# First attention: scores and weighings in pairs of steps, copies behind the third exponential

## The edit

In a quad TensorE used to take scores and weighings in turn: scores 1, weighing 2 of the quad before, scores 2, weighing 3, scores 3, weighing 0 of this quad, scores 0 of the next quad, weighing 1. Now it takes scores 1 and 2, the projections of queries and keys (odd quads), weighings 2 and 3 of the quad before, the projection of half of the values (first quad), scores 3 and scores 0 of the next quad, weighings 0 and 1. ScalarE used to make the high parts of the projections ahead of a quad's second exponential and the copy of the outputs ahead of the third; now both stand ahead of the fourth. The matmuls, their shapes and all tiles are the same.

```diff
--- before.py
+++ after.py
@@ -554,33 +554,33 @@
                     for g in range(QUADS):
                         group, n = QUADS * b + g, 2 * b + g // 2 + 2
                         batch = (b + 1) % BATCH
-                        for i in range(3):
+                        for i in range(2):
                             pe.wait_ge(exp_done, 4 * group + i + 2)
                             scores(g, i + 1)
-
-                            if g % 2 == 1 and i == 0:
-                                if g == 1:
-                                    pe.wait_ge(v_free, n)
-                                else:
-                                    pe.wait_ge(proj_lo, 2 * n - 1)
-                                fill("q0", g // 2, bass.ds(batch * W, W))
-                                pe.wait_ge(turn_free, group + 1)
-                                if g == 1:
-                                    pe.wait_ge(ctx_split, b + 2)
-                                fill("k0", g // 2, None)
-                            if i < 2:
-                                weigh(group - 1, (g - 1) % QUADS, i + 2)
+                        if g % 2 == 1:
+                            if g == 1:
+                                pe.wait_ge(v_free, n)
                             else:
-                                weigh(group, g, 0)
-                            if g == 0 and i == 1:
                                 pe.wait_ge(proj_lo, 2 * n - 1)
-                                pe.wait_ge(v_free, n - 1)
-                                fill_values(1)
+                            fill("q0", g // 2, bass.ds(batch * W, W))
+                            pe.wait_ge(turn_free, group + 1)
+                            if g == 1:
+                                pe.wait_ge(ctx_split, b + 2)
+                            fill("k0", g // 2, None)
+                        for i in range(2):
+                            weigh(group - 1, (g - 1) % QUADS, i + 2)
+                        if g == 0:
+                            pe.wait_ge(proj_lo, 2 * n - 1)
+                            pe.wait_ge(v_free, n - 1)
+                            fill_values(1)
+                        pe.wait_ge(exp_done, 4 * group + 4)
+                        scores(g, 3)
                         if g % 2:
                             pe.wait_ge(slots_in[1 - g // 2], 16 * COPIES * (b + 1 + g // 2))
                         pe.wait_ge(exp_done, 4 * group + 5)
                         scores((g + 1) % QUADS, 0)
-                        weigh(group, g, 1)
+                        for i in range(2):
+                            weigh(group, g, i)
                         if g % 2:
                             pe.wait_ge(proj_lo, 2 * n + 2)
                         else:
@@ -626,9 +626,9 @@
                     for g in range(QUADS):
                         group, par = QUADS * b + g, g % 2
                         for i in range(KT):
-                            if i == 1 and g % 2 == 1:
-                                high(2 * b + g // 2 + 2, g // 2)
-                            if i == 2:
+                            if i == 3:
+                                if g % 2 == 1:
+                                    high(2 * b + g // 2 + 2, g // 2)
                                 copy_outputs(group - 1, 1 - par)
                             act.wait_ge(score_done, 4 * group + i + 1)
                             act.wait_ge(pv_done, 4 * group + i + 1)
```

## The program it belongs to

```python
q = _nan_clean(proj(hs, Wq, bq, S))
k = _nan_clean(proj(at, Wk, bk, T))
v = _nan_clean(proj(at, Wv, bv, T))
scores = jnp.einsum('bhsd,bhtd->bhst', q, k) / scale
scores = jnp.clip(scores, -50.0, 50.0)
...
scores = jnp.where(attend, scores, -10000.0)
scores = jnp.clip(scores, -50.0, 50.0)
probs = jax.nn.softmax(scores, axis=-1)
...
ctx = jnp.einsum('bhst,bhtd->bhsd', probs, v)
```

## The kernel as it stood

| | |
|---|---|
| time, median of 3 runs | 1159.79 us (1156.76 to 1160.38) |
| profiled execution, span | 1179.8 us |
| TensorE matmul busy in the span | 987.9 us (84%) |
| TensorE weight load busy | 638.4 us (54%) |
| VectorE busy | 802.3 us (68%) |
| ScalarE busy | 718.2 us (61%) |
| GpSimd busy | 546.8 us (46%) |
| first attention's exponentials (L635), 64 of them | 63.3 us busy, 1024 ns each |
| first attention's clips (L485), 64 of them | 80.0 us busy, 1260 ns each |

### Profiler output for the unedited kernel

The page is one execution under the profiler, slowest core; times in us unless marked ns, Lnnn a source line. Parts: engine busy times, 40 slices in busy tenths (PEclk is TensorE's granted clock), DMA queues, the critical chain, the costliest instruction groups (busy, mean ns, idle before and its releaser), DMA issues. The chain is left out here.

```text
span 1179.8 us, 24007 instructions
## 1 busy us (share of the span) xinstructions
PE 987.9 (84%) x8372; PEld 638.4 (54%) x8372; DVE 802.3 (68%) x1245; ACT 718.2 (61%) x1188; POOL 546.8 (46%) x607
## 2 busy tenths in 40 slices
PE   3799962789999998678449999999999996579994
PEld 3355541579999997456302333333333334368993
DVE  5222246348888874688989898898889833537875
ACT  3476724126777761356539898888888884315870
POOL 5477734500000005344167788878878885430005
PEclk9899986889999998799759999999999999689997
DMA  5766772415777752110000000000000000234883
GB/s 202 205 184 182 184 256 67 139 41 172 229 228 229 219 180 72 36 36 1 1 0 2 2 2 1 2 2 2 1 1 2 2 2 27 78 119 138 270 260 117
DMA packets 81917, 114.72 MB, mean 97 GB/s; under 512 B 9520, under 2 KB 52144, under 8 KB 81456
## 3 DMA queue, kind: packets, MB, share of 16 engines
q1 hardware_dynamic: 78192, 105.30, 29.8%
q0 software_dynamic: 3072, 8.39, 2.2%
q10 hardware_dynamic: 576, 0.01, 0.0%
HBM read 87.45 MB, written 26.21 MB: 96 GB/s over the span
## 5 line engine op out<-in xcount | busy, mean ns | idle before, releaser
L1790 ACT ACTIVATE exps<-score,k_scale 128x512 f32<-128x512 f32 x512 | 313.8, 688 | 34.6 <-PE score L1633 29.7
L1805 DVE TENSOR_REDUCE most_a<-look 128x2 f32<-128x1024 f32 x256 | 304.6, 1222 | 37.2 <-PE look L1596 29.5
L1762 POOL TENSOR_SCALAR rounded_a<-exps 128x1024 f16<-128x1024 f32 x172 | 180.1, 1047 | 47.3 <-ACT exps L1790 37.5
L1633 PE MATMUL score<-q_now_a,ki_stack 64*128 64x512 bf16 x512 | 159.4, 385 | 5.5 <-ACT exps L1790 5.5
L998 POOL DMA_INDIRECT xn_f<-expert_rows_out,place_f x16 | 15.9, 994 | 319.4 <-DMA expert_rows_out<-rows_out_f 315.1
L1596 PE MATMUL look<-k_stack,q_stack 64*128 64x512 bf16 x512 | 147.1, 403 | 14.2 <-DVE most_a L1805 9.5
L1645 PE MATMUL out<-exps,sum_col_a 128*32 128x256 f32 x2048 | 157.1, 386 | 0.6 <-ACT exps L1790 0.6
L1151 DVE TENSOR_TENSOR weights_lo_f<-weights_raw_f,weights_hi_f 128x768 fp32r<-128x768 f32 x113 | 108.2, 958 | 0.2
L485 POOL TENSOR_SCALAR probs<-probs,exp_max_now,exp_min 128x1024 f32<-128x1024 f32 x64 | 80.0, 1260 | 42.5 <-ACT probs L635 42.5
L1762 POOL TENSOR_SCALAR rows<-exps 128x1024 f16<-128x1024 f32 x84 | 88.0, 1047 | 19.7 <-ACT exps L1790 15.0
L1101 ACT ACTIVATE weights_hi_f<-weights_raw_f 128x768 fp32r<-128x768 f32 x113 | 94.7, 838 | 0.0
(11 more groups left out here) (338 smaller groups left out, 2416.8 us busy)
## 6 DMA issues: line engine op xcount, KB each, us to landing
weights_raw_f<-in_gu_f SPq DMA_DIRECT2D x125, 256.0 KB
weights_raw_f<-in_d_f SPq DMA_DIRECT2D x125, 128.0 KB
keys<-flat_k_halves SPq DMA_DIRECT2D x40, 256.0 KB, 4.7
rows_in_f<-expert_rows_in SPq DMA_DIRECT2D x34, 256.0 KB, 3.3
expert_rows_out<-rows_out_f SPq DMA_DIRECT2D x32, 256.0 KB, 3.2
flat_k_halves<-flat_k SPq DMA_DIRECT2D x20, 256.0 KB, 2.6
queries<-flat_q_halves SPq DMA_DIRECT2D x80, 64.0 KB, 2.3
expert_rows_in<-blank_o SPq DMA_DIRECT2D x1, 4608.0 KB, 15.4
```

The lines of the kernel that those rows point to most:

```text
L1633: pe.matmul(score[n % SCORES][:, :], sh.ki_stack[rows, group % PAIRS, c * P:(c + 1) * P], q_now[group % 2][rows, :], start=True, stop=True ...
L1762: pool.tensor_scalar(rounded[step % ROUNDED][:, :, :], exps[step % EXPS][:, :, :], 1.0, -SHIFT if step // 2 % 2 else SHIFT, ALU.mult, ALU. ...
L1790: act.activation(exps[step % EXPS][:, h, :], score[(2 * step + h) % SCORES][:, :], ACT.Exp, scale=sh.k_scale[:, c, 2 * (group % PAIRS) + h ...
L1805: dve.tensor_reduce(most[n // UNITS % 2][:, n % UNITS // KT, :, n % KT], look[bank_of["look", n]][:, :, :], AX.X, ALU.max).then_inc(look_r ...
```

## Forecast, written ahead of the run

The prediction took TensorE to bound the batch loop, busy 28.09 of 29.00 us a turn. Saving 10.9 us of changes between scores and weighings, less 1.6 us of waits, gave -9.3 us: 1150.5 us, range 1145.5 to 1157.5.

## On the chip

The edit cost 0.61% of the run time.

The changed kernel takes 1166.53 us (median of 4 runs, 1164.69 to 1167.23) against 1159.94 us for the kernel before (median of 4 runs): a ratio of 1.0061 with a 95% interval of 1.0046 to 1.0076. It is slower by 6.6 us.

The account below looks back on a forecast made before the run.

Parts of the forecast that it names:

- TensorE sets the pace: In the batch loop, from about 38 to 154 us, TensorE was said to be busy 28.09 of 29.00 us a turn.
- 10.9 us of gain: Over 16 quads, 32 changes from scores to weighing saved at 0.20 us and 32 back at 0.14 us.
- 1.6 us of new waits: In the loop, the second of two adjacent scores asks for its bank earlier: 0.2 us in half of the quads.
- a wait of 0.75 us: In a quad without fills before the change, scores were said to wait 0.75 us for the exponentials of step i - 2.
- The high parts, moved back, delay only the fourth exponential: On ScalarE in a quad, output copy and high parts delay only an exponential wanted two matmul groups later; no cost summed.
- The strongest way to the other side: Quads become score-exponential-score chains or reloads land late: 1 us per quad against 0.7 gained, 1165 us; slower by over 0.3%: 0.06.

## Review

### Why the prediction was wrong

**The main cause of the measured outcome.** The kernel became 6.6 us slower because ScalarE takes the high parts of the coming batch's query and key projections (what it copies out of PSUM first, for the way through DRAM into the slots) behind a quad's third exponential. That exponential waits 2.40 us for a weighing that stands behind the projections, so the store to DRAM starts 4.02 us behind its projection instead of 1.14 us, and the reload into the slots behind it starts late. The reload needs about 11 us; it then lands after TensorE wants the first scores of the next batch (waits of 2.95, 1.69, 1.62 and 1.62 us, two of them followed by a fallen clock), and after the loop's end too (1.8 us more). With the high parts ahead of the third exponential, and all else as changed, the kernel took 1151.83 us, a ratio of 0.9937 (0.9916 to 0.9958) to the kernel before. There the store came 1.14 us behind its projection again, and no wait on the reload was left in the loop. With the loop's reload taken out, the first attention of the changed kernel became 14.7 us shorter, that of the kernel before 4.4 us.

**TensorE sets the pace, and its order loses time between scores and weighings: right.** In the kernel before TensorE was busy for 27.96 of 28.87 us in a turn of the loop over batches. With scores and weighings in pairs and the high parts ahead of the third exponential it was busy for 26.25 of 26.58 us, for the same matmuls. The Trainium skill (TensorEngine Tiling (Array Packing), Key Properties) says that a change of the tiling mode drains the engine. The trace agrees that a change costs time: the scores use 128*128 and the weighings 128*32 tiles, and the same two scores and two weighings took 1.02 + 1.00 us in pairs and 2 x 0.66 + 2 x 0.57 = 2.46 us in turn. That the time lost is the drain is not shown.

**10.9 us of gain less 1.6 us of new waits: the net was met with the high parts one exponential earlier, partly by luck, and not in this kernel.** The prediction expected 0.20 and 0.14 us for each change of kind saved, and 9.3 us net. Where two scores follow freely, they saved 0.30 us and not 0.20, and two weighings 0.14, which was a bare estimate. But in three quads of four the second pair of scores waits for the third exponential and takes 1.51 us instead of 1.02, where the prediction had 0.2 us in half of the quads. It had read a wait of 0.75 us for the kernel before; that is the idle time of the weight load, and the matmul behind it stood idle for only 0.27. By these figures the gain is an estimated 16 x 0.88 = 14.1 us and these waits 12 x 0.49 = 5.9 us: both terms were too small, and their errors nearly cancelled. Net, a turn saved 2.29 us and the loop 9.3 us when the high parts were on time. The end gave back 1.3 us, since the last reload takes its 10 to 11 us however short the quads are: 9.09 us from the loop to the next block instead of 7.82. The first attention then was 8.05 us shorter.

**The high parts, moved back, delay only the fourth exponential, which is wanted two groups of matmuls later: wrong, and this is the step that failed.** The prediction put nothing in its sum for them. It looked at who waits for the exponential behind the high parts, and not at who waits for the high parts. Their result goes to VectorE, to DRAM, back into the slots and only then to TensorE. In the trace of the kernel before this path had room: its reload began at 109.01 and needed 11 us, and the scores that read it came at 122.74, so 2.7 us were left. In the changed kernel the same reload began at 87.16 and the scores behind it at 98.21, 11.05 us later: none was left. With ScalarE's order alone changed (high parts and output copy ahead of the fourth exponential) and TensorE's untouched, the kernel took 1164.71 us (ratio 1.0044, 1.0024 to 1.0064) and showed waits of 0.99 to 1.71 us on the reload. Even the direct effect on the fourth exponential was not free: with no reload at all, a turn was 27.79 us with the late high parts and 26.58 us (with the reload) without them.

**A second thing overlooked: the exponential waits for a weighing.** An exponential writes over what the same step's weighing of the quad before reads. TensorE's new order has the projections ahead of two weighings, and so it holds the third exponential until the projections and the first of the weighings are through, 2.40 us in the trace. So the high parts behind it are late by more than one exponential. This wait is not what TensorE's new order added to the delay, though: with TensorE's old order and ScalarE's new one the third exponential waited 2.31 us for scores that stand behind the projections too, and the store came 4.60 us behind its projection, against 4.02 in the changed kernel. The wait for the weighing stands in the code (`pv_done` ahead of each exponential), not in the rows that the prediction used.

**The strongest way to the other side** named reloads landing behind the shortened quads, with 1165 us. The reloads did land late, and the time came near; but they were late because the store was, and not because the quads were short: with quads shorter still and the high parts ahead of the third exponential, TensorE waited for none in the loop. The time was priced by a bare guess of 1 us a quad, so that its nearness is luck, and a slower kernel had been given a chance of 0.06. The reload's slack of 2.7 us could have been read beforehand, against a store that moves by an exponential of 1.03 us and its wait.

**Was ScalarE's order to be left alone?** No. With TensorE's pairs and ScalarE's old order the kernel took 1161.40 us (ratio 1.0029, 1.0017 to 1.0041): no wait on the reload, but a turn of 29.55 us, since the second exponential then stands behind the high part of the keys (1.1 us in each odd quad) and the earlier output copy cost 0.7 us more in another. ScalarE's order by itself and TensorE's order by itself are both losses; together, with the high parts one exponential earlier, they are a gain.

### What to carry to other kernels

When work is moved back on an engine, follow its result to the last reader, through stores and reloads, and compare the delay with the slack of that path, read as the time between the landing and the first use; the instruction that it moves in front of is only one of two customers. When another engine's list is put in another order, go through the waits for free buffers as well as those for data, since another one may end last in the new order. A place between "too early, it blocks" and "too late, it starves the transfer" may exist one step away: here the same two instructions ahead of the second, third and fourth exponential gave 1161, 1152 and 1167 us (in the first of these the output copy stood one exponential earlier too).

### What the runs showed of the hardware

- A stall can cost more than its own length. After waits of 2.95 and 1.69 us in the changed kernel the granted clock of TensorE was 0.53 and 0.66 over the next 2 us, part of that time at its lower level (1.2 GHz of 2.4), and the pair of weighings took 1.94 and 1.93 us instead of 1.07. After its two waits of 1.62 us the clock stayed at 1.00, and so it did after one of 1.71 us in the kernel with ScalarE's order alone changed; the length of the wait alone does not decide it. The turns with the first kind took 31.46 and 30.18 us, the next one 28.61 us. Less the differences of the waits (1.33 and 0.07 us), the slow clock cost an estimated 1.5 us each time.
- The way through DRAM is long. The store of the queries (two transfers of 128 KB) landed 1.8 to 2.3 us after its issue in the medians of the five kernels that reload in the loop, and in their loops it took 10.4 to 12.2 us from the first issue of a half's reload (twelve transfers) to its last landing. The mean DMA share of a turn, 0.63 to 0.74, hides how this runs: in the changed kernel, from 87 us on, the share was 0.77, 0.48 and 0.58 in three stretches of 2 us, while the queue issued the transfers, and then 1.02, 1.10 and 0.98 until the last one landed, with the DMA engines full. That is not the whole of it: a reload of the other half took 10.70 us at a mean share of 0.68, against 10.93 us at 0.81 here. What would shorten it is not shown. The Trainium skill (DMA: Bandwidth & Descriptors, Anatomy of one DMA — SWDGE (gpsimd) path) gives about 2.0 us plus the bytes over 436e3 a us for a transfer issued on GpSimd's path; by that an estimate for 128 KB is 2.3 us. These stores were issued on SP's queue and took 1.8 to 2.3 us, which is near it.
